# Another order of the steps in the first layer's period, and fewer waits in front of instructions

**Trace summary.** One profiled execution on the slowest core, in us unless ns is written; L12 is line 12 of the kernel. 1 busy time (PEld: TensorE's weight loads), 2 busy tenths in 40 slices (PEclk: granted clock), 3 DMA queues, 4 the chain that ended last, 5 costly groups with the idle time before them and its releaser, 6 DMA issues.

```text
span 2971.8 us, 71998 instructions
## 1 busy us (share of the span) xinstructions
PE 2792.8 (94%) x27076; PEld 1596.6 (54%) x27076; DVE 2399.3 (81%) x4452; ACT 2074.8 (70%) x4411; POOL 1542.5 (52%) x1355
## 2 busy tenths in 40 slices
PE   5999999999999996999999999999999999999998
PEld 2555555555555553555555555555555555555554
DVE  6777777777777776888888888888888888888886
ACT  3777777677677765777777777777777777777764
POOL 2333333333333333665666666666666666666664
PEclk8999999999999998999999999999999999999999
DMA  4222222222222224454454464464454454454452
GB/s 126 59 55 55 66 67 56 68 58 57 55 58 61 55 55 128 109 142 113 115 145 118 110 148 115 111 150 113 111 149 113 112 149 112 112 146 115 111 147 69
DMA packets 272089, 298.15 MB, mean 100 GB/s; under 512 B 30848, under 2 KB 235648, under 8 KB 271488
## 3 DMA queue, kind: packets, MB, share of 16 engines
q1 hardware_dynamic: 247424, 274.70, 37.0%
q10 hardware_dynamic: 24320, 18.85, 2.0%
HBM read 141.39 MB, written 25.69 MB: 56 GB/s over the span
## 4 chain that ended last, share of the span: by engine, by line
PE 48%; DVE 6%; issue 3%; ACT 2%; DMA 1%; POOL 1%; SPq 0%; ACTq 0%; DVEq 0%; POOLq 0%
PE l_ps_out L1703 7%; PE l_ps_any L1592 5%; PE l_ps_any L1593 5%; PE l_ps_any L1594 5%; PE l_ps_exp L1684 4%; PE l_ps_any L1740 4%; PE l_ps_exp L1686 4%; PE l_ps_any L1749 4%; PE l_ps_any L1659 3%; PE l_ps_sum L1725 2%; PE l_ps_exp L1688 2%; PE l_ps_any L1664 1%; PE l_ps_any L1586 1%; DVE l_yT L1533 1%; DVE l_select L1431 1%
## 5 line engine op out<-in xcount | busy, mean ns | idle before, releaser
L1268 POOL TENSOR_TENSOR stage<-l_p_in,stage 128x512 f16<-128x512 f32 x640 | 759.3, 1198 | 405.5 <-ACT l_p_in L1381 404.5
L695 DVE TENSOR_REDUCE neg_max<-ps_any 128x1 f32<-128x384 f32 (+3 forms) x704 | 413.2, 635 | 118.3 <-PE ps_any L824 117.9
L1377 ACT ACTIVATE stage<-l_ps_exp 128x512 f16<-128x512 f32 x640 | 388.2, 607 | 157.3 <-PE l_ps_exp L1688 135.9
L1277 POOL TENSOR_TENSOR l_hid<-l_hid,l_spread 128x512 f32<-128x512 f32 x256 | 340.8, 1336 | 247.4 <-DVE l_hid L1546 211.8
L555 ACT ACTIVATE probs<-ps_exp 128x512 f32<-128x512 f32 x640 | 348.0, 605 | 95.4 <-PE ps_exp L839 90.6
L469 POOL TENSOR_SCALAR_AFFINE_SELECT probs<-probs 128x512 f32<-128x512 f32 x256 | 165.4, 664 | 441.6 <-ACT probs L555 441.6
L1381 ACT ACTIVATE l_p_in<-l_ps_exp 128x512 f32<-128x512 f32 x640 | 390.3, 610 | 0.0
L1513 DVE TENSOR_REDUCE l_neg_max<-l_ps_any 128x2 f32<-128x768 f32 (+2 forms) x384 | 310.9, 863 | 17.0 <-PE l_ps_any L1664 13.9
L822 PE MATMUL ps_any<-k_st,q_st 120*128 120x128 f16 (+3 forms) x1024 | 255.6, 305 | 70.8 <-DMA k_st<-stack_scratch 43.8
L1684 PE MATMUL l_ps_exp<-l_q_a,l_k_a 128*128 128x512 f16 (+3 forms) x1024 | 304.8, 300 | 3.2 <-DMA l_q_b<-l_max_row 1.6
L1686 PE MATMUL l_ps_exp<-l_q_b,l_k_b 66*128 66x512 f16 (+3 forms) x1024 | 295.5, 300 | 0.0
(11 more groups left out here) (262 smaller groups left out, 6739.1 us busy)
## 6 DMA issues: line engine op xcount, KB each, us to landing
l_spread<-route_scratch SPq DMA_DIRECT2D x128, 512.0 KB, 5.0
l_q_a<-l_q_hi SPq DMA_DIRECT2D x256, 128.0 KB, 2.4
l_y_rec<-rec_scratch SPq DMA_DIRECT2D x128, 256.0 KB, 4.6
l_q_b<-l_q_lo SPq DMA_DIRECT2D x128, 128.0 KB, 2.4
l_k_a<-l_k_hi SPq DMA_DIRECT2D x128, 128.0 KB, 2.6
l_k_a<-l_k_lo SPq DMA_DIRECT2D x128, 128.0 KB, 2.8
l_k_b<-l_k_hi SPq DMA_DIRECT2D x128, 128.0 KB, 2.7
q_st<-rot_hi SPq DMA_DIRECT2D x64, 128.0 KB
```

What stands on the lines that cost most here:

```text
L695: nc.vector.tensor_reduce(neg_max[:, n % 2, heads[0]:heads[0] + k, t], src, AX.X, ALU.max, negate=True).then_inc(drained["dve"], 1)
L1268: nc.gpsimd.tensor_tensor(probs[:, n % 2, 1, u], p_in[:, m % P_SLOTS], probs[:, n % 2, 0, u], ALU.subtract).then_inc(p_lo_ok.sem, 1)
L1277: nc.gpsimd.tensor_tensor(at, at, spread[:, c % 3, n % SPREAD], ALU.mult).then_inc(weighted.sem, 1)
L1377: nc.scalar.activation(probs[:, n % 2, 0, u], bank, ACT.Exp, scale=float(HD1) ** -0.5).then_inc(exp_done.sem, 1)
```

**Old kernel.**

- Time, median of 3 (lowest to highest): 2973.04 us (2971.9 to 2975.1)
- The profiled execution: its own time, its span: 2973.48 us, 2971.8 us
- TensorE (PE) busy: 2792.8 us, 94%
- VectorE (DVE) busy: 2399.3 us, 81%
- ScalarE (ACT) busy: 2074.8 us, 70%
- GpSimd (POOL) busy: 1542.5 us, 52%
- DMA, 16 engines: q1 37.0%, q10 2.0%

**Reference program.**

```python
xn = _layernorm(x, axis=-1)
x = x + L0_attn(xn, ...) + L0_ffn(xn, ...)     # 16 heads of 8, shared rotary key of 32, soft mixture of 8 experts
xn = _layernorm(x, axis=-1)
x = x + L1_attn(xn, ...) + L1_ffn(xn, ...)     # 16 heads of 64, 16 experts with top 8, one shared expert

# layer 0, attention
scores = einsum('bqhd,bkhd->bhqk', q, k) + einsum('bqr,bkr->bqk', q_rope, k_rope)[:, None]
w = softmax(where(causal, -inf, scores / sqrt(HD + D_R)));  attn = einsum('bhqk,bkhd->bqhd', w, v) @ W_o
# layer 0, feed-forward
logits = einsum('bnd,esd->bnes', rmsnorm(x), rmsnorm(slot_embeds))
slots = einsum('bnd,bnes->besd', xn, softmax(logits, axis=1))
eo = gelu(einsum(slots, w1) + b1) @ w2 + b2;   out = einsum('bmd,bnm->bnd', eo, softmax over e*s of logits)
```

**Patch.** Beside it, where several waits stand before one instruction, one of them is written first, and some are left out, in both layers. The kinds of edit, each once:

```diff
@@ layer 0, ScalarE: soft_s and soft_c (8 a batch) don't wait for their bank to be filled
-                    nc.scalar.activation(w[:, n], full(act, f"logits{name[4:]}{b}_{n}"), ACT.Exp, bias=neg[:, n:n + 1],
+                    logits = ps_any[:, banks.at[f"logits{name[4:]}{b}_{n}"]]
+                    nc.scalar.activation(w[:, n], logits, ACT.Exp, bias=neg[:, n:n + 1],
@@ both layers, ScalarE: exp
+                    act.wait_ge(exp_full.sem, exp_full.at(g, u + 1))
                     if u == 0 and g >= 2:
                         act.wait_ge(pv_done.sem, pv_done.at(g - 1, 0))
-                    act.wait_ge(exp_full.sem, exp_full.at(g, u + 1))
@@ layer 0, VectorE: dispatch, and in the same way combine, slots, low_q, low_k (11 a batch)
-                    bank = full(dve, f"dispatch{b}_{n}")
+                    bank = ps_any[:, banks.at[f"dispatch{b}_{n}"]]
                     dve.wait_ge(turned_hi.sem, turned_hi.at(b, n + 1))
@@ layer 0, TensorE: logits_s and logits_c (6 of 8 a batch)
-                    emptied(pe, f"xfT{b}")
+                    if n == 0:
+                        emptied(pe, f"xfT{b}")
@@ layer 1, VectorE: low_part
-                bank = full(dve, name)
                 dve.wait_ge(sem.sem, count)
+                bank = ps_any[:, banks.at[name]]
@@ layer 1, TensorE: values, and in the same way sums
+                    pe.wait_ge(p_lo_ok.sem, p_lo_ok.at(p, 5))
                     if p:
                         pe.wait_ge(y_ok.sem, y_ok.at(p, 0))
                     if n % SET == 0:
                         emptied(pe, f"v{b}_{TB - 1}{n // SET}")
-                    pe.wait_ge(p_lo_ok.sem, p_lo_ok.at(p, 5))
```

More of the change, by code:

```diff
@@ L134 @@
 ORDER0 = (
[L135 to L159, removed]
@@ L160 @@
-    ("max", 1, 0, 3), ("max", 1, 0, 4), ("max", 1, 0, 5), ("out_rows", 0, 2), ("exp", 0, 3, 7), ("exp", 0, 3, 8),
-    ("max", 1, 0, 6), ("max", 1, 0, 7), ("exp", 0, 3, 9), ("max", 1, 0, 8), ("values", 0, 3, 0), ("max", 1, 0, 9),
-    ("max", 1, 0, 10), ("turn_rows", 0, 2), ("combine", 0, 2), ("eo_lo", 0, 0), ("combine", 0, 3), ("turn_max", 1, 0),
+    ("combine", -1, 3), ("v", 0, 0), ("attnT", -1, 0), ("max", 0, 1, 0), ("max", 0, 1, 1), ("max", 0, 1, 2),
+    ("exp", 0, 0, 0), ("exp", 0, 0, 1), ("exp", 0, 0, 2), ("out", -1, 0), ("max", 0, 1, 3), ("exp", 0, 0, 3),
@@ new lines @@
+    ("max", 0, 1, 4), ("max", 0, 1, 5), ("exp", 0, 0, 4), ("exp", 0, 0, 5), ("max", 0, 1, 6), ("exp", 0, 0, 6),
+    ("max", 0, 1, 7), ("max", 0, 1, 8), ("exp", 0, 0, 7), ("exp", 0, 0, 8), ("max", 0, 1, 9), ("max", 0, 1, 10),
+    ("logits_s", 0, 0), ("exp", 0, 0, 9), ("logits_s", 0, 1), ("turn_max", 0, 1), ("logits_s", 0, 2), ("share_s", 0, 0),
+    ("soft_s", 0, 0), ("values", 0, 0, 0), ("share_s", 0, 1), ("soft_s", 0, 1), ("soft_s", 0, 2), ("values", 0, 0, 1),
+    ("share_s", 0, 2), ("exp", 0, 1, 0), ("exp", 0, 1, 1), ("soft_s", 0, 3), ("logits_s", 0, 3), ("outT", -1, 0),
@@ new lines @@
+    ("share_s", 0, 3), ("exp", 0, 1, 2), ("exp", 0, 1, 3), ("exp", 0, 1, 4), ("max", 0, 2, 0), ("max", 0, 2, 1),
+    ("max", 0, 2, 2), ("values", 0, 0, 2), ("load_heads", 0, 2), ("exp", 0, 1, 5), ("max", 0, 2, 3), ("max", 0, 2, 4),
+    ("max", 0, 2, 5), ("exp", 0, 1, 6), ("exp", 0, 1, 7), ("max", 0, 2, 6), ("dispatch", 0, 0), ("dispatch", 0, 1),
+    ("dispatch", 0, 2), ("exp", 0, 1, 8), ("exp", 0, 1, 9), ("logits_c", 0, 0), ("dispatch", 0, 3), ("out_rows", 0, 0),
+    ("logits_c", 0, 1), ("norm", 1, 0), ("load_heads", 0, 3), ("soft_c", 0, 0), ("soft_c", 0, 1), ("slots", 0, 0),
@@ new lines @@
+    ("max", 0, 2, 7), ("values", 0, 1, 0), ("max", 0, 2, 8), ("hidden", 0, 0), ("max", 0, 2, 9), ("max", 0, 2, 10),
+    ("hidden", 0, 1), ("share_c", 0, 0), ("values", 0, 1, 1), ("turn_max", 0, 2), ("scale", 1, 0), ("max", 0, 3, 0),
+    ("hidden", 0, 2), ("max", 0, 3, 1), ("max", 0, 3, 2), ("hidden", 0, 3), ("max", 0, 3, 3), ("max", 0, 3, 4),
+    ("xnT", 1, 0), ("values", 0, 1, 2), ("square", 1, 0), ("exp", 0, 2, 0), ("exp", 0, 2, 1), ("max", 0, 3, 5),
+    ("max", 0, 3, 6), ("max", 0, 3, 7), ("ckv", 1, 0), ("max", 0, 3, 8), ("exp", 0, 2, 2), ("max", 0, 3, 9),
@@ new lines @@
+    ("q", 1, 0), ("exp", 0, 2, 3), ("max", 0, 3, 10), ("k", 1, 0), ("exp", 0, 2, 4), ("share_c", 0, 1), ("low_q", 1, 0),
+    ("low_k", 1, 0), ("exp", 0, 2, 5), ("r", 1, 0), ("turn_max", 0, 3), ("exp", 0, 2, 6), ("logits_c", 0, 2),
+    ("exp", 0, 2, 7), ("turn_rows", 0, 0), ("out_rows", 0, 1), ("exp", 0, 2, 8), ("soft_c", 0, 2), ("exp", 0, 2, 9),
+    ("xf", 1, 0), ("expert_out", 0, 0), ("exp", 0, 3, 0), ("share_c", 0, 2), ("logits_c", 0, 3), ("xfT", 1, 0),
+    ("exp", 0, 3, 1), ("exp", 0, 3, 2), ("values", 0, 2, 0), ("values", 0, 2, 1), ("load_heads", 1, 0), ("load", 2, 0),
@@ new lines @@
+    ("values", 0, 2, 2), ("soft_c", 0, 3), ("exp", 0, 3, 3), ("out_rows", 0, 2), ("turn_rows", 0, 1), ("eo_lo", 0, 0),
+    ("load_heads", 1, 1), ("exp", 0, 3, 4), ("share_c", 0, 3), ("exp", 0, 3, 5), ("exp", 0, 3, 6), ("max", 1, 0, 0),
+    ("turn_rows", 0, 2), ("max", 1, 0, 1), ("max", 1, 0, 2), ("max", 1, 0, 3), ("exp", 0, 3, 7), ("max", 1, 0, 4),
+    ("exp", 0, 3, 8), ("exp", 0, 3, 9), ("max", 1, 0, 5), ("values", 0, 3, 0), ("max", 1, 0, 6), ("max", 1, 0, 7),
+    ("max", 1, 0, 8), ("combine", 0, 0), ("combine", 0, 1), ("values", 0, 3, 1), ("values", 0, 3, 2), ("max", 1, 0, 9),
@@ L163 @@
+    ("out_rows", 0, 3), ("max", 1, 0, 10), ("turn_rows", 0, 3), ("combine", 0, 2), ("turn_max", 1, 0),
 )
@@ L565, in _ @@
                         act.wait_ge(late_loaded, all_late)
+                    bank = full(act, f"hidden{b}_{n}")
                     if b and n == 0:
                         filling(act, f"expert_out{b - 1}")
-                    bank = full(act, f"hidden{b}_{n}")
                     for hb in range(HB):
@@ L661, in _ @@
                 if name == "slots":
-                    bank = full(dve, f"slots{b}")
+                    bank = ps_any[:, banks.at[f"slots{b}"]]
                     dve.wait_ge(slots_hi.sem, slots_hi.at(b, 1))
@@ L670, in _ @@
                     dve.wait_ge(hi_ok.sem, hi_ok.at(b, 1 if name == "low_q" else 2))
-                    nc.vector.tensor_tensor(lo[:], full(dve, f"{name[4:]}{b}"), hi[:], ALU.subtract
+                    nc.vector.tensor_tensor(lo[:], ps_any[:, banks.at[f"{name[4:]}{b}"]], hi[:], ALU.subtract
                                             ).then_inc(drained["dve"], 1)
@@ L709, in _ @@
                 if name == "combine":
-                    bank = full(dve, f"combine{b}_{n}")
+                    bank = ps_any[:, banks.at[f"combine{b}_{n}"]]
                     dve.wait_ge(turned_hi.sem, turned_hi.at(b, 4 + n + 1))
@@ L1370, in _ @@
                     p, u = PAIRS * b + n, step[3]
+                    act.wait_ge(exp_full.sem, exp_full.at(p, u + 1))
                     if u == 0 and p >= 2:
@@ L1373, in _ @@
                         act.wait_ge(summed.sem, summed.at(p - 1, 0))
-                    act.wait_ge(exp_full.sem, exp_full.at(p, u + 1))
                     m = 5 * p + u
```

**Estimate beforehand.** TensorE was taken to bound layer 0, busy 210.13 of 226 us, so its waits add to every period. 2973 - 38 (loads) + 15 (new stalls) = 2950 us, range 2925 to 2976.

**Effect.** The edit saved 2.5% of the run time.

| | before | after |
|---|---|---|
| Time, median of 4 (lowest to highest) | 2972.94 us (2971.9 to 2975.1) | 2898.06 us (2896.45 to 2900.17) |
| Ratio, 95% interval | | 0.975 (0.9738 to 0.9762) |
| The profiled execution: its time, its span | 2973.48, 2971.8 us | 2899.65, 2897.9 us |
| First score product for layer 1's exponentials | 1183.0 us | 1114.0 us |
| From there to the last such product | 1757.2 us | 1753.1 us |

The change saves 74.9 us, 2.5%. In the profiled executions 69.0 us of it are gained before layer 1's exponentials begin, 62.8 of them in the 15 periods between ScalarE's first and last table load in front of `hidden` (1026.7 us before, 963.9 after). Layer 1, whose table is the same, is 4.1 us shorter, which is little more than its scatter: in six executions of kernels that leave layer 1 as it was, its stretch took 1755.2 to 1758.3 us.

A forecast was written before the change was run, and what follows sets the result against it.

The forecast's parts named there:

- the new stalls: Layer 0, four banks: the new order also makes new stalls, given 1 us per period, 15 us added.
- the waits left out: Nearly all on ScalarE and VectorE, which have slack; on TensorE only 6 a batch go; no gain in the sum.
- the wait for the loads: TensorE, layer 0, first max units of groups 0 and 1: about 2.5 of 2.8 us per batch go, 38 us.
- work per unit: TensorE: max unit about 0.35 us, exp unit 0.34; some 1.5 us more work before group 0's max unit, over 2 for group 1.
- shift place: TensorE's other waits, for hidden (5.0 us) and the shares (5.0 us) in 9 periods, would only move elsewhere.
- waits written first change little: Writing certain waits first was claimed to change little; the sum gives it no term.
- Layer 1 within 3 us: Layer 1, whose order is kept, stays within 3 us.
- The rival, slower by stalls on the banks: TensorE waits for ScalarE's and VectorE's bank reads, 3.5 us or more per period against 2.5 won: 2990 us; slower, chance 0.15.

**Why the prediction was wrong: the new stalls had the wrong sign, and the waits left out were put at nothing.**

I forecast 2950 us, at best 2925, and the kernel takes 2898.06. The direction was right. The sum was: 38 us less for the loads, 15 us more for new stalls, nothing for the waits. Measured it is about 38 less, 16 less and 20 less.

- **The main cause, the wait for the loads: right in kind, and its size came out with some luck.** TensorE bounds layer 0 and stood still twice per batch until SyncE's eight copies of the next heads' queries and keys had landed. With that wait taken away in the old order (six of the eight copies left out) the kernel took 2921.71 us, 50.0 less, so the wait was fully on the path. The new table alone took 2917.57 us, 54.2 less, and TensorE's wait for the loads fell from 43.8 to 10.4 us. With the copies left out in both tables they still differ by 16.5 us, which leaves some 38 us of the table's gain to the loads. I had forecast 38, but as nearly all of a wait of 2.8 us per batch, 42 us. It was worth 50.0 us, and the new table covers about three quarters of it: with the copies left out the new table gains another 12.3 us (66.5 against 54.2). The step behind it, work per unit, was loose too: between the first copy's issue and group 0's first max unit there is 2.2 us more work where I had counted 1.5 (7.94 against 5.74 us), and two exp units, priced at 0.34 us each from busy time, gave 0.4 us together when put ahead of the load, since overlapping matmuls make the mean time of one longer than its step (0.23 us). Moving only the first max unit of each group past two exp units gained nothing (2970.50 against 2971.74 us), as the exp unit now met its own wait for the row of maxima, 19.9 us in all.
- **"With four banks a new order also makes new stalls; I give them 1 us per period, 15 us": wrong sign.** Apart from the loads the new table gains about 16 us. With the copies left out in both tables the traces put 5.7 us of it in the 15 periods and 7.3 at the start and the end of layer 0, which the prediction did not look at. With the new table and the old waits TensorE no longer waits for the softmax weights `disp_s` on ScalarE (10.1 us before), for the weights on GpSimd (8.7) and for the copy of the maxima `max_row` (3.9), while its wait for ScalarE behind `hidden`, the experts' first product, grew from 9.0 to 19.3. One reason is seen: ScalarE's second switch of its function table now falls in front of an exp unit, where the engine sits idle for 0.3 us in all instead of 13.4. What each of these is worth was not isolated. I took small waits that the trace showed as things that would only "shift place".
- **"The waits left out are nearly all on ScalarE and VectorE, which have slack", and "waits written first change little": wrong, a term put at nothing.** With the new waits and the old table the kernel took 2947.24 us, 24.5 less; on top of the new table they bring about 20 (74.9 against 54.2 us less). In the old table two of the edits, both on ScalarE, make 23.4 us by themselves (2949.34 us): dropping the wait for the bank in the two softmaxes, and writing the wait for the bank first in `hidden`. ScalarE was 70% busy, but these steps stand between TensorE and its banks. In front of them ScalarE loads a function table, 1283 ns, and in the kernel before it began only after TensorE's product had come: it sat idle 19.3 and 13.4 us in front of these loads, and TensorE then waited 23.0 us for banks (`disp_s` 10.1, `hT`, the output of `hidden`, 9.0, `max_row` 3.9). With the two edits ScalarE waits 1.7 and 0.3 us there and TensorE 1.2 us for the three. In the new table the idle time in front of the load at `hidden` is 29.1 us with the old waits and 2.2 with the new ones. The idle time was in the trace of before; I counted waits and did not ask what else stood between the wait and the instruction. The Trainium skill has in "ScalarE: Activation LUTs", section "What ACT_TABLE_LOAD costs", 1283 ns for the load itself, which this trace agrees with to the nanosecond, and 2.66 us for a switch with a drain of some 1380 ns added; here the whole switch, from the end of one activation to the start of the next, took 1.31 us (475.22 to 476.53), and the measurement decides. The Trainium skill says on the same page, in the section "Step-by-step: what each stage is for", that the compiler places the load right before the activation that needs it. What the runs add is that the load runs under the wait that is written first, or the only one, and after a wait that is written later; that the first one stays with the activation and the others become instructions ahead of the load is my reading of it.
- **Layer 1 within 3 us: as good as met.** Its stretch shrank from 1757.2 to 1753.1 us, and to 1754.3 with the new waits and the old table. Six executions that leave layer 1 as it was took 1755.2 to 1758.3 us, so its waits bring a few microseconds at most.
- **The rival, slower by stalls on the banks**: not met. TensorE's waits for banks and shares fell from 31.7 to 7.8 us and its new wait, for the row of maxima, is 7.6 us. The low end of the range, 2925 us, allowed for little beyond the loads' wait.

**What to carry to other kernels.**

Price a load's wait by two views, since neither is exact: taking it away gained 50.0 us where the matmuls' idle time said 43.8 and the weight loads' 50.1, and in the new table some 12 us where they said 10.4 and 14.7. See what else lands while the engine waits, or the gain is taken by the next landing. Where an instruction that needs a table switch has several waits, write first the one that comes last, and drop those that it implies: the switch then runs under the wait. An engine's slack says nothing about a step of it that holds a bank the bounding engine needs.

**What the runs showed of the hardware.**

- A table load of ScalarE (1283 ns) does not wait for the data of its activation if the wait for that data is the only one or is written first: in the kernel after, it began at 456.13 us, 0.02 us after the activation before it had ended, was over at 457.41, and the activation followed at 457.87, when the product was there. With the same table and the wait for the data written second, the load began after 1.81 us of idling and the activation 0.02 us behind it.
- Eight copies issued by SyncE one after another take about 0.65 us each, and TensorE goes on some 2.5 us after the last issue ends (515.39 against 512.94 us in the kernel before). The Trainium skill has in "DMA: Bandwidth & Descriptors", section "Anatomy of one DMA — SWDGE (gpsimd) path", a fixed cost of about 2.0 us for a transfer that GpSimd issues; these are issued by SyncE, and the 2.5 us are near it. Here the larger part of the 7.41 us from the first issue to the first max unit is the eight issues, 4.96 us.
